# GpSimd takes the keys of a tile as one operation of 1024 columns, in place; x gets 12 slots

**Trace summary.** One profiled execution on the slowest core, in us unless ns is written; L12 is line 12 of the kernel. 1 busy time (PEld: TensorE's weight loads), 2 busy tenths in 40 slices (PEclk: granted clock), 3 DMA queues, 4 the chain that ended last, 5 costly groups with the idle time before them and its releaser, 6 DMA issues.

```text
span 459.8 us, 8229 instructions
## 1 busy us (share of the span) xinstructions
PE 424.4 (92%) x2533; PEld 260.7 (57%) x2533; DVE 408.7 (89%) x831; ACT 298.5 (65%) x509; POOL 363.2 (79%) x249
## 2 busy tenths in 40 slices
PE   4785598999999999999999999999999999999985
PEld 2542364566566566666666556666566665666653
DVE  4899999998998999999999999999999998777771
ACT  3364376666677676667677767666767777766630
POOL 3589567898797888888788888898888888888960
PEclk9998799999999999999999999999999999999998
DMA  6902124554344544543444443554355443433323
GB/s 186 306 1 46 29 56 101 138 137 119 112 107 124 137 111 117 137 129 113 123 135 100 130 131 97 137 137 118 110 137 137 110 121 87 61 84 93 87 73 115
DMA packets 102996, 52.03 MB, mean 113 GB/s; under 512 B 68800, under 2 KB 102976, under 8 KB 102976
## 3 DMA queue, kind: packets, MB, share of 16 engines
q1 hardware_dynamic: 102976, 51.79, 42.3%
HBM read 18.22 MB, written 16.78 MB: 76 GB/s over the span
## 4 chain that ended last, share of the span: by engine, by line
DVE 39%; PE 37%; issue 11%; DMA 8%; DVEq 1%; SPq 1%; POOL 1%; ACT 0%; POOLq 0%
PE product L418 9%; PE product L420 8%; PE product L419 8%; DVE w_sum L1021 6%; DVE xs L1041 5%; DVE z_lo L952 5%; DVE zero_bank L1046 4%; DVE bn L962 4%; DVE pooled L1026 4%; DMA xs<-in_L_attn_hidden_states 3%; PE result_bank L458 3%; DMA result<-xs 3%; PE result_bank L438 2%; PE result_bank L436 2%; PE result_bank L437 2%
## 5 line engine op out<-in xcount | busy, mean ns | idle before, releaser
L418 PE MATMUL product<-z_hi,w_hi 128*128 128x512 f16 x384 | 146.9, 383 | 13.6 <-DVE attn L1034 6.7
L419 PE MATMUL product<-z_lo,w_hi 128*128 128x512 f16 x384 | 146.7, 382 | 0.0
L420 PE MATMUL product<-z_hi,w_lo 128*128 128x512 f16 x384 | 146.7, 382 | 0.0
L811 POOL TENSOR_TENSOR pooled_in<-keys_w,w_sum_inv 128x512 f32<-128x512 f32 x64 | 81.5, 1274 | 39.8 <-ACT w_sum_inv L627 34.3
L609 ACT ACTIVATE w<-product,att_bias,att_scale 128x512 f32<-128x512 f32 x64 | 49.7, 777 | 87.1 <-PE product L420 86.4
L800 POOL TENSOR_TENSOR keys_w<-keys,w 128x512 f32<-128x512 f32 x64 | 81.4, 1271 | 16.8 <-ACT keys L615 16.7
L1021 DVE TENSOR_TENSOR_SCAN w_sum<-w,zero_bank 128x512 f32<-128x512 f32 x64 | 77.7, 1214 | 6.9 <-ACT w L609 5.5
L1026 DVE TENSOR_TENSOR_SCAN pooled<-pooled_in,zero_bank 128x512 f32<-128x512 f32 x64 | 75.9, 1188 | 2.0 <-POOL pooled_in L811 2.0
L823 POOL TENSOR_TENSOR d_parts<-xd,d_parts 128x1024 f16<-128x1024 f32 x32 | 68.2, 2130 | 7.8 <-ACT d_parts L576 7.8
L438 PE MATMUL result_bank<-w_lo,d_turned 128*128 128x256 f16 x256 | 71.1, 278 | 0.0
L436 PE MATMUL result_bank<-w_hi,d_turned 128*128 128x256 f16 x256 | 71.1, 278 | 0.0
(11 more groups left out here) (99 smaller groups left out, 598.6 us busy)
## 6 DMA issues: line engine op xcount, KB each, us to landing
xs<-in_L_attn_hidden_states SPq DMA_DIRECT2D x32, 512.0 KB, 3.4
result<-xs SPq DMA_DIRECT2D x31, 512.0 KB, 3.0
d_turned<-d_parts SPq DMA_TRANSPOSE x32, 4.3
result<-xs SPq DMA_DIRECT2D x2, 256.0 KB, 2.2
wka_nat<-in_L_attn_Wka SPq DMA_DIRECT2D x1, 256.0 KB, 2.6
w_nat<-in_L_attn_Wk SPq DMA_DIRECT2D x1, 256.0 KB, 3.0
w_nat<-in_L_ffn_weight SPq DMA_DIRECT2D x1, 256.0 KB, 5.2
w_nat<-in_L_attn_Wv SPq DMA_DIRECT2D x1, 256.0 KB, 5.4
```

Of the source, the lines that this page charges most:

```text
L418: pe.matmul(bank[:], w_hi[m][:, f, rows], hi[:, f, :], start=(f == 0), stop=False)
L419: pe.matmul(bank[:], w_hi[m][:, f, rows], lo[:, f, :], start=False, stop=False)
L420: last = pe.matmul(bank[:], w_lo[m][:, f, rows], hi[:, f, :], start=False, stop=(f == H - 1))
L811: pool.tensor_tensor(pooled_in[:, i, h], keys_w[:, i, h], w_sum_inv[:, i, h], ALU.mult).then_inc(pin_done, 1)
```

**Starting point.**

| what | value |
|---|---|
| time, median of three runs | 462.77 us (461.72 to 464.16) |
| the profiled execution, its own time and its span | 461.66 us, span 459.8 us |
| busy, share of the span | PE 92%, DVE 89%, POOL 79%, ACT 65% |
| from 200 to 260 us, busy of 60 us | PE 59.29, DVE 56.26, POOL 50.24, ACT 42.10; granted clock 1.00 |
| TensorE's first product of a tile, two tiles in a row, starts at | 240.72 and 253.59 us |
| VectorE's waits for x (statistics), whole span | 14.1 us in 17 waits, longest 5.5 us |
| the same, from 120 to 400 us | 6.3 us in 13 waits, longest 1.2 us |
| GpSimd's wait for the keys, for 1/sum | 16.7 us in 24 waits, 34.3 us in 31 waits |

**Task.**

```python
xn = layernorm(x)
h = layer_norm(xn, gamma, beta)
keys = h @ Wk.T + bk
values = h @ Wv.T + bv
w = exp((keys @ Wka.T + bka) / sqrt(256))
w = w / cumsum(w, axis=1)                 # along the tokens
attn = cumsum(w * keys, axis=1) * values
ffn = dequantised(quantise(xn)) @ dequantised(quantise(weight)).T + bias   # blocks of 32, FP6 grid
out = x + attn + ffn
```

**Modification.** Two operations of GpSimd on one half each become one on both halves, for the product with w and for the quotient, and both write over the keys. The running sums of w, their logarithms and their inverses share one buffer as well. GpSimd makes the dequantised operand ahead of the product. VectorE takes both quotient sums one after the other, with only `refine(1)` between. x gets 12 slots; in step n tile n+9 is loaded, into the slot of tile n-3, ahead of the store of tile n-2.

```diff
@@ -52,7 +52,7 @@
 AX_X = mybir.AxisListType.X
 UNROLL = 4
-X_RING = 8
+X_RING = 12
 Z_RING = 4
 GROUP = 4
 AHEAD = 5
@@ -163,12 +163,8 @@
         d_parts = sb("d_parts", [P, 2, 2, J, D], F16)
         d_turned = sb("d_turned", [P, 2, 2, J, H, P], F16)
         w = sb("w", [P, 2, H, S])
-        w_sum = sb("w_sum", [P, 2, H, S])
-        w_sum_ln = sb("w_sum_ln", [P, 2, H, S])
-        w_sum_inv = sb("w_sum_inv", [P, 2, H, S])
+        sums = sb("sums", [P, 2, H, S])
         keys = sb("keys", [P, 2, H, S])
-        keys_w = sb("keys_w", [P, 2, H, S])
-        pooled_in = sb("pooled_in", [P, 2, H, S])
         pooled = sb("pooled", [P, 2, H, S])
         attn = sb("attn", [P, 2, H, S])
@@ -308,7 +304,7 @@
             with nc.allow_non_contiguous_dma(reason="four bias columns, once"):
                 for m, src in enumerate((bka, bk, bv, bf)):
                     sp.dma_start(b_col[:, m, :], src.rearrange("(h p) -> p h", p=P)).then_inc(s_cols, 16)
-            for n in range(1, X_RING):
+            for n in range(1, 8):
                 if n >= UNROLL:
                     sp.wait_ge(x_in[n % UNROLL], 16)
@@ -328,44 +324,54 @@
                     sp.dma_start_transpose(d_turned[:, i].rearrange("p a j h t -> p (a j h) t"),
                                            d_parts[:, i].rearrange("p a j d -> p (a j d)")).then_inc(d_in[i], 16)
-            def step(n, k):
+            def store(n, k):
                 if runs(n, -2):
-                    s = k - 2
                     place = xs[:, (n - 2) % X_RING]
                     result = out[n - 2].rearrange("(j p) d -> p j d", p=P)
-                    more = not isinstance(n, int) or n + X_RING - 2 < B
-                    finished, was_stored, was_loaded = 2 * (n - 2) + 2, 16 * ((n - 2) // UNROLL) + 16, 16 * ((n - 2) // UNROLL) + 32
+                    finished = 2 * (n - 2) + 2
                     if not isinstance(n, int):
-
-                        for value in (finished, was_stored, was_loaded):
-                            sp.compute_val(value)
-
+                        sp.compute_val(finished)
                     if k == LAST:
                         sp.wait_ge(res_done, finished - 1)
-                        sp.dma_start(result[:, :J // 2], place[:, :J // 2]).then_inc(stored[s % UNROLL], 16)
+                        sp.dma_start(result[:, :J // 2], place[:, :J // 2]).then_inc(stored[(k - 2) % UNROLL], 16)
                         sp.wait_ge(res_done, finished)
-                        sp.dma_start(result[:, J // 2:], place[:, J // 2:]).then_inc(stored[s % UNROLL], 16)
+                        sp.dma_start(result[:, J // 2:], place[:, J // 2:]).then_inc(stored[(k - 2) % UNROLL], 16)
                         return
                     sp.wait_ge(res_done, finished)
-                    sp.dma_start(result, place).then_inc(stored[s % UNROLL], 16)
-                    if more:
-
-                        sp.wait_ge(stored[s % UNROLL], was_stored)
-                        sp.wait_ge(x_in[s % UNROLL], was_loaded)
-                        sp.dma_start(place, x[n + X_RING - 2].rearrange("(j p) d -> p j d", p=P)).then_inc(x_in[s % UNROLL], 16)
+                    sp.dma_start(result, place).then_inc(stored[(k - 2) % UNROLL], 16)
+
+            def load_next(n, k):
+
+                if isinstance(n, int) and (n < 0 or n + X_RING - 3 >= B):
+                    return
+                if k < 3:
+                    for m in ((8,), (9,), (10, 11))[k]:
+                        sp.wait_ge(x_in[m % UNROLL], 16 * (m // UNROLL))
+                        load(m, m, m % UNROLL)
+                    return
+                s = (k - 3) % UNROLL
+                was_stored, was_loaded = 16 * ((n - 3) // UNROLL) + 16, 16 * ((n - 3) // UNROLL) + 48
+                if not isinstance(n, int):
+                    for value in (was_stored, was_loaded):
+                        sp.compute_val(value)
+                sp.wait_ge(stored[s], was_stored)
+                sp.wait_ge(x_in[s], was_loaded)
+                sp.dma_start(xs[:, (n - 3) % X_RING], x[n + X_RING - 3].rearrange("(j p) d -> p j d", p=P)).then_inc(x_in[s], 16)
+
+            def step(n, k):
+                load_next(n, k)
+                store(n, k)
+                turn_d(n, k)
             for n in range(LOOP0):
                 step(n, n)
-                turn_d(n, n)
-            load_turns = (B - X_RING + 2 - LOOP0) // UNROLL
+            load_turns = (B - X_RING + 3 - LOOP0) // UNROLL
             with sp.Fori(0, load_turns) as turn:
                 for k in range(UNROLL):
                     step(turn * UNROLL + (LOOP0 + k), LOOP0 + k)
-                    turn_d(turn * UNROLL + (LOOP0 + k), LOOP0 + k)
             for n in range(LOOP0 + load_turns * UNROLL, LAST + 1):
                 step(n, n)
-                turn_d(n, n)
             for k in range(UNROLL):
                 sp.wait_ge(stored[k], 16 * (B // UNROLL) + (16 if k == (B - 1) % UNROLL else 0))
@@ -605,26 +611,26 @@
                         if k == 0 and h == 0:
                             act.wait_ge(s_coef, 1)
                         wait(act, att_done, 2 * n + 1 + h)
-                        wait(act, kw_done, 2 * (n - 2) + 1 + h)
+                        wait(act, kw_done, n - 1)
                         act.activation(w[:, k % 2, h], G[2 * h][:], ACT.Exp, bias=att_bias[:, h:h + 1],
                                        scale=att_scale[:, h:h + 1]).then_inc(w_done, 1)
                 def take_keys(h):
                     if runs(n, 0):
                         wait(act, key_done, 2 * n + 1 + h)
+                        wait(act, pooled_done, 2 * (n - 2) + 1 + h)
                         act.activation(keys[:, k % 2, h], G[2 * h + 1][:], ACT.Identity, bias=key_bias_col[:, h:h + 1],
                                        scale=key_scale[:, h:h + 1]).then_inc(keys_done, 1)
                 def log_sum(h):
                     if runs(n, 0):
                         wait(act, sum_done, 2 * n + 1 + h)
-                        act.activation(w_sum_ln[:, k % 2, h], w_sum[:, k % 2, h], ACT.Ln).then_inc(lns_done, 1)
+                        act.activation(sums[:, k % 2, h], sums[:, k % 2, h], ACT.Ln).then_inc(lns_done, 1)
                 def inv_sum(h):
                     if runs(n, 0):
                         wait(act, lns_done, 2 * n + 1 + h)
-                        wait(act, pin_done, 2 * (n - 2) + 1 + h)
-                        act.activation(w_sum_inv[:, k % 2, h], w_sum_ln[:, k % 2, h], ACT.Exp, scale=-1.0).then_inc(inv_done, 1)
+                        act.activation(sums[:, k % 2, h], sums[:, k % 2, h], ACT.Exp, scale=-1.0).then_inc(inv_done, 1)
                 def normalise(j):
                     if runs(n, 1):
@@ -794,27 +800,27 @@
                         pool.tensor_tensor(blocks(q8[:, i]), blocks(z[:, i]), per_block(q_mul[:, i]), ALU.mult,
                                            saturate=False).then_inc(q_done, 1)
-                def weigh_keys(h):
-                    if runs(n, 0):
-                        wait(pool, keys_done, 2 * n + 1 + h)
-                        pool.tensor_tensor(keys_w[:, i, h], keys[:, i, h], w[:, i, h], ALU.mult).then_inc(kw_done, 1)
-
-                def divide(h):
-                    if runs(n, 0):
-                        if h == 0 and k > 2:
-
-                            wait(pool, q_done, n + 1)
-                            wait(pool, dlo_done, n - 1)
-                        wait(pool, kw_done, 2 * n + 1 + h)
-                        wait(pool, inv_done, 2 * n + 1 + h)
-                        wait(pool, pooled_done, 2 * (n - 2) + 1 + h)
-                        pool.tensor_tensor(pooled_in[:, i, h], keys_w[:, i, h], w_sum_inv[:, i, h], ALU.mult).then_inc(pin_done, 1)
+                def weigh_keys():
+                    if runs(n, 0):
+                        wait(pool, w_done, 2 * n + 2)
+                        wait(pool, keys_done, 2 * n + 2)
+                        pool.tensor_tensor(keys[:, i], keys[:, i], w[:, i], ALU.mult).then_inc(kw_done, 1)
+
+                def divide():
+                    if runs(n, 0):
+                        wait(pool, kw_done, n + 1)
+                        wait(pool, inv_done, 2 * n + 2)
+                        pool.tensor_tensor(keys[:, i], keys[:, i], sums[:, i], ALU.mult).then_inc(pin_done, 1)
                 def dequantise():
                     if runs(n, 0):
-                        if k <= 2:
-                            wait(pool, q_done, n + 1)
-                            wait(pool, dlo_done, n - 1)
+                        made, read = n + 1, n - 1
+                        if not isinstance(n, int):
+                            for value in (made, read):
+                                pool.compute_val(value)
+                        pool.wait_ge(s_id, 2)
+                        wait(pool, q_done, made)
+                        wait(pool, dlo_done, read)
```

(18 more changed lines are left out.)

**Estimate beforehand.** It took a loop from tile to tile through VectorE, ScalarE and GpSimd as the bound: 7.4 + 1.3 + 4.7 + 0.3 = 13.7 us, 0.85 more than before, 24 us over some 28 tiles; forecast 486 us, range 475 to 497.

**Effect.** New time over old: 1.0458, so slower.

The changed kernel takes 484.44 us (median of 4 runs, 482.67 to 485.65) against 463.25 us of the kernel before (median of 4 runs as well): a ratio of 1.0458, 95% interval 1.0413 to 1.0503. The profiled execution took 482.67 us, span 480.7 us, 20.9 us longer than before.

A forecast was written before the change was run, and what follows sets the result against it.

The forecast's parts named there:

- What bounds the kernel before: In the kernel before, TensorE and VectorE share the limit, both busy nearly all of a tile's about 12.8 us.
- The ring's pieces: Loop from tile to tile: VectorE 7.4 us, ScalarE 1.3, GpSimd's two operations 4.7, four hand-overs 0.3, sum 13.7 us.
- The way through ScalarE: The loop's path from VectorE's second sum of the weights to ScalarE's logarithm and second keys, 1.3 us.
- 0.85 us on 28 tiles, 24 us: The loop of 13.7 us makes each tile 0.85 us longer than now; over some 28 tiles 24 us.
- What the change saves is off the ring: GpSimd's two fixed costs a tile and 14.1 us of waits for x lie off the loop; VectorE would wait elsewhere.
- Without the ring: 456 us, by 6.3 us of waits for x: If the loop binds no more than before, the steady part's 6.3 us of waits for x come back: 456 us.
- The other case named in the forecast: GpSimd does 1024 columns in 1.9 us, the loop is 12.8 us, time 456 us; any faster result had chance 0.07.

**Why the prediction came out close, and which terms were mis-sized.**

The kernel got slower, 463.25 to 484.44 us, because the joined product and quotient on GpSimd close a ring from tile to tile that no engine's speed elsewhere can shorten. The second half's keys come from ScalarE only after the second logarithm. The product on both halves waits for them, the quotient follows, both quotient sums on VectorE wait for the quotient, and the next tile's sums of the weights, on which the next second logarithm waits, stand behind them on VectorE. In the trace this ring takes 13.34 to 13.53 us in three steps of four, 14.30 us in the fourth and 13.63 us on average, against 12.88 us a tile before. Two runs show it from two sides. With GpSimd's two operations alone back in halves the kernel took 452.53 us. With the operations left joined, and only ScalarE's order changed so that the normalisation and the keys come ahead of the logarithms, it took 457.14 us.

- *What bounds the kernel before: TensorE and VectorE, about 12.8 us a tile.* 12.88 us measured over 16 tiles. With TensorE full a tile takes 12.57 to 12.61 us, as the two runs with the ring open show, so only some 0.3 us a tile were to be had from the order of the engines.
- *The ring's pieces.* The forecast put 7.4 us on VectorE, 1.3 on ScalarE, 4.7 on GpSimd and 0.3 for hand-overs, 13.7 us. GpSimd's two operations took 2.36 and 2.35 us, together the 4.7 us estimated, and ScalarE's logarithm and keys 1.28 us. VectorE's piece, from the start of the quotient sums at 254.26 us to the end of the second sum of the weights at 261.36 us, took 7.1 us in an ordinary step, 0.3 less than forecast; the remaining 0.4 us of that step's 13.53 us are hand-overs. In every fourth step VectorE's work on the inverse standard deviations of four tiles adds about 0.9 us to it (3.18 - 2.24), and the forecast put this at nothing. The two misses nearly cancel: that the sum of 13.7 us lies within 0.1 us of the average of 13.63 us is in part luck.
- *The way through ScalarE.* The forecast went from the second sum of the weights straight to the second logarithm. In the trace of the changed kernel the chain goes by another way of almost the same length: first sum, first logarithm and inverse, second normalisation, second logarithm. The second logarithm starts at 261.55 us, 0.19 us after the second sum ends, when ScalarE is done with the normalisation. This cost little, but it is why moving the second half's keys alone ahead of that normalisation did not bring the kernel back: it took 476.11 us, since the normalisation was then the late one.
- *0.85 us on 28 tiles, 24 us.* This term was mis-sized: it was 0.75 us a tile, 18.2 us from tile 7 to the last quotient sum. The start up to tile 7 added 5.5 us, which comes with the joined operations as well: with GpSimd's two operations in halves tile 7's first weights started at 124.87 us, against 131.62 us. At the end 2.8 us came back; 20.9 us in all, so that 486 us was forecast for 484.44.
- *What the change saves is off the ring.* Right for the loads: with x back in 8 slots and the rest of the change kept the kernel took 485.11 us. GpSimd was busy for 9.7 us less in all (363.2 - 353.5), and the kernel was slower all the same.
- *Without the ring: 456 us, by 6.3 us of waits for x.* The other case named in the forecast, 1.9 us for each joined operation, did not come about; they took 2.35 us and more. Its time for a kernel whose ring does not bind was near the 452.53 and 457.14 us measured, but by luck, as its reason was wrong. With GpSimd's two operations in halves and GpSimd and VectorE in their order of before, the slots and buffers of the change alone brought 2.1 us (461.71 against 463.82). From 120 to 400 us VectorE's 6.3 us of waits for x were gone, and its waits for TensorE's results had grown from 6.4 to 12.9 us. The gain that was overlooked is in the order: the first quotient sum behind the low parts of z, and the dequantisation ahead of the product, took the same kernel from 461.71 to 452.53 us; the two were not tried one by one.

The Trainium skill's page "GPSIMD Engine Reference", section 3.1, gives 4497 ns for an addition of two inputs on 2048 columns of 32-bit floating-point numbers. By half that page's figure 1024 columns would take 2.25 us, an estimate that lies 5% under the 2.36 us measured here for a product. By the traces 512 more columns of the product cost 2362 - 1271 = 1091 ns, 2.1 ns a column.

The Trainium skill's page "Perfetto Trace Analysis", section "Optimization Strategy", asks for what blocks an engine in its gaps and how that can start sooner or be done faster. Here, sooner alone gave 27.3 us: TensorE's product for the keys was there in time, as ScalarE waited only 0.5 us for one in the whole span, and only the place of the keys in ScalarE's order held them back.

**What to carry to other kernels.**

Before two operations are joined to save a fixed cost, follow the later of their inputs around to the next tile: when the joined result feeds what makes that input again, add up the ring, and compare the sum with the time of a tile, not the busy shares. Here joining saved about 0.19 us an operation and closed a ring 0.75 us longer than a tile. Where a ring waits for an engine's order alone, another order can open it: here that gave 27.3 us, against 31.9 us for undoing the joining. After opening one, look for the next, since the operation moved ahead makes another one late.

**What the runs showed of the hardware.**

GpSimd's product on 32-bit operands has a fixed part of about 0.19 us, an estimate that takes the rest to grow evenly with the columns: 2 x 1271 - 2362 = 180 ns for the product with the weights and 2 x 1274 - 2348 = 200 ns for the quotient. With one operand and the output of 16 bits, 1024 columns took 2.13 us, and with an 8-bit operand or output and a scale a block 1.91 us, in the same trace. Writing over its own input cost it nothing that these runs show: a half took 1.27 to 1.28 us both ways.
